# Attention with its value matmuls in bursts of two steps, and PSUM dealt as four banks of row maxima, three of scores and one of outputs

**Profiler page.** How to read it: one execution, slowest core, us unless ns; L and a number is a source line. 1 busy time by engine, 2 the same in 40 slices (tenths; PEclk the granted TensorE clock), 3 DMA queues, 4 the chain that set the end, 5 groups by cost and what they waited for, 6 DMA issues and landing times. The chain is left out here.

```text
span 671.0 us, 9824 instructions; the slowest of 8 cores (669.1 to 671.0 us)
## 1 busy us (share of the span) xinstructions
PE 631.1 (94%) x3224; PEld 299.3 (45%) x3224; DVE 568.1 (85%) x1066; ACT 431.9 (64%) x816; POOL 154.5 (23%) x215
## 2 busy tenths in 40 slices
PE   0598999999899999999999999999999999998997
PEld 0566767777655423323322233332332233355675
DVE  6988978897459999999999998999999994689784
ACT  3555456684663577777777788777777777843432
POOL 4465455541143500000100100001001010135421
PEclk9999999999999999999999999999999999999999
DMA  8200000000046440300301203003000000000001
GB/s 231 86 2 5 0 1 0 1 1 0 1 122 156 127 96 1 72 9 1 72 9 31 50 1 73 8 2 71 9 2 3 7 1 9 1 1 0 1 16 48
DMA packets 17955, 22.30 MB, mean 33 GB/s; under 512 B 4080, under 2 KB 15088, under 8 KB 17648
## 3 DMA queue, kind: packets, MB, share of 16 engines
q1 hardware_dynamic: 17904, 21.67, 12.9%
HBM read 14.75 MB, written 5.77 MB: 31 GB/s over the span
## 5 line engine op out<-in xcount | busy, mean ns | idle before, releaser
L1664 DVE TENSOR_REDUCE row_max<-ps 128x1 f32<-128x512 f32 x512 | 323.2, 682 | 24.8 <-PE ps L1795 24.2
L1795 PE MATMUL ps<-K,Q 96*128 96x512 bf16 x512 | 191.8, 382 | 1.4 <-issue 0.9
L1882 PE MATMUL ps<-Q,K 99*128 99x512 bf16 x512 | 169.8, 379 | 0.2 <-ACT V L1614 0.2
L1643 ACT ACTIVATE y<-ps 128x512 f32<-128x512 f32 x256 | 131.9, 603 | 37.4 <-PE ps L1882 37.0
L1643 ACT ACTIVATE yT<-ps 128x512 f32<-128x512 f32 x256 | 132.0, 602 | 37.2 <-PE ps L1882 35.9
L1215 PE MATMUL ps<-w_ffn,zT 128*128 128x352 f32 x384 | 118.3, 460 | 5.3 <-DVE h_f L1078 3.8
L1795 PEld LDWEIGHTS ps<-K,Q 96*128 96x128 bf16 x512 | 49.4, 97 | 152.8 <-DVE row_max L1664 88.4
L1215 PEld LDWEIGHTS ps<-w_ffn,zT 128*128 128x128 f32 x384 | 71.1, 190 | 41.5 <-issue 3.3
L1882 PEld LDWEIGHTS ps<-Q,K 99*128 99x128 bf16 x512 | 49.6, 98 | 54.0 <-ACT y L1643 5.4
L1804 PE MATMUL ps<-yT,V 128*32 128x512 f32 x512 | 68.2, 605 | 0.5 <-ACT yT L1643 0.5
L1804 PE MATMUL ps<-y,V 128*32 128x512 f32 x512 | 68.2, 605 | 0.0
(11 more groups left out here) (147 smaller groups left out, 656.2 us busy)
## 6 DMA issues: line engine op xcount, KB each, us to landing
k_parts<-qk_part SPq DMA_DIRECT2D x24, 128.0 KB
K<-k_parts SPq DMA_DIRECT2D x7, 384.0 KB, 5.0
x_res<-in_x SPq DMA_DIRECT2D x2, 1024.0 KB, 11.6
K<-k_parts SPq DMA_DIRECT2D x7, 256.0 KB, 6.1
q_parts<-qk_part SPq DMA_DIRECT2D x12, 128.0 KB
Q<-q_parts SPq DMA_DIRECT2D x16, 96.0 KB, 2.2
Q<-q_parts SPq DMA_DIRECT2D x16, 64.0 KB, 2.0
Q<-neg_turned SPq DMA_DIRECT2D x64, 1.5 KB
```

What stands on the lines that cost most here:

```text
L1643: nc.scalar.activation(probs[(DUO * n + c // 2) % PROBS][:, c % 2 * 512:(c % 2 + 1) * 512], ps_s[:, c], ACT.Exp, scale=float(DH) ** -0.5). ...
L1664: nc.vector.tensor_reduce(mx[:, r % SLOTS, kb, t:t + 1], ps_b[:, bank, :], AX.X, ALU.max).then_inc(bank_free, 1)
L1795: nc.tensor.matmul(ps_b[:, bank, :], Q[g % SLOTS][0:PRODUCTS, of * P:(of + 1) * P], K[g % SLOTS][0:PRODUCTS, at:at + 512], start=True, sto ...
L1882: nc.tensor.matmul(ps_s[:, c], K[g % SLOTS][:, e * S + kt * P:e * S + (kt + 1) * P], Q[g % SLOTS][:, at:at + 512], start=True, stop=True). ...
```

**Timings so far.**

| what | value |
|---|---|
| time, median of 3 runs | 698.49 us (673.91 to 721.05) |
| time of the profiled execution | 672.76 us |
| its span, slowest core | 671.0 us (all cores 669.1 to 671.0) |
| granted TensorE clock | 1.0 on every core |
| PE busy | 631.1 us, 94% |
| DVE busy | 568.1 us, 85% |
| ACT busy | 431.9 us, 64% |
| POOL busy | 154.5 us, 23% |

**Reference program.**

```python
x = x + 0.5 * ffn(layernorm(x), w_gate, w_up, w_down)       # fp4 quantised linears
x = x + attn(layernorm(x), w_qkv, w_out)
x = x + 0.5 * ffn(layernorm(x), w_gate, w_up, w_down)

def attn(x, w_qkv, w_out):                                   # x: 4 x 2048 x 256, float32
    q, k, v = split(einsum('bte,fe->btf', x, w_qkv), heads=16, dim=16)
    scores = einsum('bihd,bjhd->bhij', q, k) * 16 ** -0.5
    weights = softmax(scores)
    return einsum('btf,ef->bte', concat(einsum('bhij,bjhd->bhid', weights, v)), w_out)
```

**Change tried.** Row maxima get a ring of four banks (6, 7, 5, 3), scores a ring of three (0, 1, 2), outputs keep bank 4. A score matmul now waits for the exponential three scores back, where it waited for the one four back. The value matmuls of two steps are done together, behind every second step. The late projections of Q and K use bank 2 alone, where they used 2 and 3 in turn. Heads are projected into banks 5 and 6.

```diff
--- before.py
+++ after.py
@@ -1398,14 +1398,15 @@
 class Ring:
 
 
-    BANKS = 3
+    HOMES = (6, 7, 5, 3)
+    BANKS = len(HOMES)
 
     def __init__(self):
         self.n = 0
 
     def next(self):
         n, self.n = self.n, self.n + 1
-        return n, (n + 1) % self.BANKS
+        return n, self.HOMES[n % self.BANKS]
 
 
 def project_heads(nc, m, to, tile, alone):
@@ -1461,6 +1462,7 @@
 
     MAXIMA, SCORES, VALUES = "MSV"
     ORDER = "MSSMSMSMV"
+    BURST = 2
 
     LEAD_TURN = 2
 
@@ -1497,15 +1499,15 @@
 
 
         ps = m.ps
-        ps_s = ps[:, 0:4]
-        ps_o, ps_b = ps[:, 4], ps[:, 5:5 + Ring.BANKS]
-        ps_p = ps_b[:, 0:2].rearrange("p r (t d) -> p (r t) d", d=D)
-        ps_z = ps_b[:, 2, 0:D]
+        ps_s, SCORE_BANKS = ps[:, 0:3], 3
+        ps_o = ps[:, 4]
+        ps_p = ps[:, 5:7].rearrange("p r (t d) -> p (r t) d", d=D)
+        ps_z = ps[:, 7, 0:D]
         ps_T = ps[:, 0:4].rearrange("p (r k) t -> p r k t", k=KD)
         ps_v = ps[:, 0:2].rearrange("p r (j d) -> p r j d", j=2)
 
         def ps_job(n):
-            return ps[:, 4 + n % EARLY_BANKS] if early(n) else ps[:, 2 + n % 2]
+            return ps[:, 4 + n % EARLY_BANKS] if early(n) else ps[:, 2]
 
         qk_done, v_done, v_kept = sem("qk_done"), sem("v_done"), sem("v_kept")
         high, middle, low = sem("high_part"), sem("middle_part"), sem("low_part")
@@ -1640,7 +1642,7 @@
                             if n >= PROBS // DUO:
 
                                 act.wait_ge(pv_done, n + 1 - PROBS // DUO)
-                            nc.scalar.activation(probs[(DUO * n + c // 2) % PROBS][:, c % 2 * 512:(c % 2 + 1) * 512], ps_s[:, c], ACT.Exp,
+                            nc.scalar.activation(probs[(DUO * n + c // 2) % PROBS][:, c % 2 * 512:(c % 2 + 1) * 512], ps_s[:, (n * 4 + c) % SCORE_BANKS], ACT.Exp,
                                                  scale=float(DH) ** -0.5).then_inc(exped, 1)
                             if r >= 1 and (st, c) == COPY_AT:
                                 copy_out(nc, act, m, r - 1)
@@ -1661,7 +1663,7 @@
                     n, bank = ring.next()
                     t, kb = unit_of(r, k)
                     dve.wait_ge(bank_full, n + 1)
-                    nc.vector.tensor_reduce(mx[:, r % SLOTS, kb, t:t + 1], ps_b[:, bank, :], AX.X, ALU.max).then_inc(bank_free, 1)
+                    nc.vector.tensor_reduce(mx[:, r % SLOTS, kb, t:t + 1], ps[:, bank, :], AX.X, ALU.max).then_inc(bank_free, 1)
 
                 def minus_max(r):
 
@@ -1754,8 +1756,8 @@
 
                     if EARLY_BANKS <= n < EARLY:
                         pe.wait_ge(rested, n + 1 - EARLY_BANKS)
-                    if n >= EARLY + 2:
-                        pe.wait_ge(whole_kept, n - 1 - EARLY)
+                    if n >= EARLY + 1:
+                        pe.wait_ge(whole_kept, n - EARLY)
                     at = (of_k * GROUPS + f) * P
                     for k in range(KD):
                         last = nc.tensor.matmul(ps_job(n), m.w_qkvT[:, k, at:at + P], yT[:, i, k, :],
@@ -1792,7 +1794,7 @@
                     if n >= Ring.BANKS:
                         pe.wait_ge(bank_free, n + 1 - Ring.BANKS)
                     of, at = r % DUO * TILES + t, t // CHUNK * S + kb * 512
-                    nc.tensor.matmul(ps_b[:, bank, :], Q[g % SLOTS][0:PRODUCTS, of * P:(of + 1) * P],
+                    nc.tensor.matmul(ps[:, bank, :], Q[g % SLOTS][0:PRODUCTS, of * P:(of + 1) * P],
                                      K[g % SLOTS][0:PRODUCTS, at:at + 512], start=True, stop=True).then_inc(bank_full, 1)
 
                 def values(r, st):
@@ -1859,8 +1861,9 @@
                         for kind in ORDER:
                             if kind == VALUES:
 
-                                if r * STEPS + st >= 1:
-                                    values(*divmod(r * STEPS + st - 1, STEPS))
+                                n = r * STEPS + st
+                                for before in range(n - BURST, n) if n and n % BURST == 0 else ():
+                                    values(*divmod(before, STEPS))
                                 continue
                             c = count[kind]
                             count[kind] += 1
@@ -1875,17 +1878,19 @@
 
                                 pe.wait_ge(v_kept, V_PIECES - DUO + 1 + c)
                             e, kt = c % DUO, DUO * st + c // DUO
-                            if r * STEPS + st >= 1:
-
-                                pe.wait_ge(exped, (r * STEPS + st - 1) * 4 + c + 1)
+                            n = (r * STEPS + st) * 4 + c
+                            if n >= SCORE_BANKS:
+
+                                pe.wait_ge(exped, n + 1 - SCORE_BANKS)
                             at = (h * DUO + e) * 512
-                            nc.tensor.matmul(ps_s[:, c], K[g % SLOTS][:, e * S + kt * P:e * S + (kt + 1) * P],
+                            nc.tensor.matmul(ps_s[:, n % SCORE_BANKS], K[g % SLOTS][:, e * S + kt * P:e * S + (kt + 1) * P],
                                              Q[g % SLOTS][:, at:at + 512], start=True, stop=True).then_inc(scored, 1)
                         if (r, st) in HEADS_AT:
                             project_early(HEADS_AT.index((r, st)))
                         if (r, st) == LAST_AT:
                             project_last()
-                values(ROUNDS - 1, STEPS - 1)
+                for before in range(STEPS - BURST, STEPS):
+                    values(ROUNDS - 1, before)
                 front.turn(pe, 0, ps_z)
```

**Forecast.** The prediction took TensorE to set the pace, at 2.84 us a step. It summed 673 + 4 (plain pairs) + 7.5 (output copies) + 2 (last round) to about 686 us, between 667 and 702.

**Outcome.** Change in run time: +2.0%.

The changed kernel takes 1.95% longer: ratio to the kernel before 1.0195, 95% interval 1.0179 to 1.0212, 687.14 and 686.66 us against 673.91 and 674.23 us. These are the executions with a full clock on every core; the medians of all executions, 734.19 and 686.36 us, hold others in which one die ran at a lower clock, and are not compared. The profiled execution after took 687.14 us, its slowest core 684.9 us.

The account below looks back on a forecast made before the run.

Parts of the forecast that it names:

- plain pairs: Two steps without output copies: about 5.75 us forecast against 5.68, about 60 x 0.07 = 4 us lost.
- the output copies: Once a round ScalarE copies outputs for 1.16 us; with three banks scores feel about 0.5 us, 15 x 0.5 = 7.5 us.
- the last round: Round without maxima: a 1.9 us burst of values outlasts three banks of scores, about 2 us lost.
- the late pieces: Late projections of Q and K in one bank: should cost about nothing.
- The gain of a burst: One of two switches into and out of the value matmuls dropped: 0.15 us behind and 0.09 ahead, 0.24 for two steps.
- the distance of two exponentials: On ScalarE, one exponential follows another every 0.515 us, from four in 2.06 us, while each takes 0.60 us.
- The chain named: Through eight scores of two steps, the last waits for the fifth exponential: about 5.75 us against 5.68.
- the chain's own follow-up: Part of the two-step sum beside the exponentials and 1.9 us of values; given no number of its own.
- The longer burst ahead of the copies: Value burst at the round's output copies: the copies stand behind it, named with three banks for about 0.5 us a round.
- the 2.84 us a step: TensorE's pace where the change acts: one step in 2.84 us, repeated 128 times.
- The other side named: Score waits fit TensorE's slack, four maxima banks feed VectorE: 14 us gained, 659 us; faster by over 2% given 0.15.

**Why the prediction was right in its sum and wrong in three of its terms.**

The forecast was 686 us, 673 us and four losses that add up to 13.5: 4 us in plain pairs of steps (two steps with one burst of value matmuls and no output copy), 7.5 us at the output copies, 2 us in the last round, nothing for the late pieces. Measured were 687 us, and by the traces the loss is spread otherwise: nothing in plain pairs, about 9 us at the copies, 3.9 us in the last round. That the sum came out is luck: 4 us too much in one term made up for 1.7 and 1.9 us too little in two others. Only the nothing for the late pieces held (33.2 us for their stage before, 32.9 after).

**The main cause of the measured outcome is the missing fourth bank of scores: with three, the output copies on ScalarE stop TensorE once a round.** ScalarE spends 1.16 us a round copying the outputs. With four banks, the scores of a whole step may be written meanwhile. With three, the fourth score waits for the first exponential, which stands in ScalarE's queue behind the copies. The step with the copies then takes 3.52 us instead of 2.84, or, with bursts, its pair 6.34 us instead of 5.66. The deal of banks alone, values after every step, took 685.6 to 686.0 us against 673.5 to 674.1. With the whole change kept and the copies of 13 of the 16 rounds cut from 512 to 32 columns the kernel took 678.3 us: 8.9 us back, where 13 x 0.68 is 8.8. The Trainium skill, "PSUM — Partial Sum Buffer", section "Engine vs sequencer instructions", calls ScalarE's queue strictly first in, first out; the trace agrees, with an exponential at 420.47 us behind copies from 419.28 us though its score was started at 419.37, 1.10 us before; elsewhere 0.42 us lie between the two.

**The gain of a burst was sized rightly, and what eats it was named rightly.** The forecast took a switch into and out of the value matmuls as 0.24 us, spared once in two steps, and let scores that wait for exponentials eat it. With bursts, four score banks and halved row-maximum reductions two steps took 5.44 us against 5.68. The Trainium skill, "TensorEngine Tiling (Array Packing)", section "Key Properties", says that changing the tiling mode drains TensorE; the trace is in line with it: 16 value instructions take 1.86 us to the next matmul and 8 take 1.00, so the second eight add 0.86 and about 0.14 belongs to the way out.

**The step that failed for plain pairs is the distance of two exponentials, taken as 0.515 us and measured at 0.48.** The chain named was the right one: the last score of a pair waits for the fifth exponential. (This is read from the trace; no run changes that wait alone.) But 0.515 came from dividing 2.06 us by four, though those 2.06 us hold three distances and the whole 0.60 us of the last one. In the trace after, the first exponential starts at 402.83 us, 0.65 behind the pair's first matmul, the fifth 1.92 us later at 404.75, and the last score starts at 405.44: 3.26 us. Then 0.23 + 0.31 us lead to the values, and 1.86 us later the next pair begins: 5.66 us, where 5.75 was forecast. Four distances too long by 0.035 are 0.14 us of it. The other way went what lies around these waits, which the forecast called the chain's own follow-up and gave no number: its sum leaves 0.79 us for it, and the trace has 0.86 (0.23 ahead of the first score, 0.09 from bank to score, 0.54 behind). So close to a tie, 0.09 us a pair is 5 us in all: 4 us lost were forecast, nothing was lost.

**The copies were sized at 0.5 us a round, without a working, and cost 0.66.** The copies start 0.14 us behind the pair's first matmul, as soon as the burst's outputs stand, so the first exponential starts 1.33 us behind that matmul instead of 0.65: 0.68 us of the 1.16 are late, and all of it reaches the pair. Fourteen rounds are 9.2 us longer, 0.66 each. The effect of three banks and its place were forecast. The longer burst ahead of the copies, which it named beside them, has no part in the cost: with three score banks and no burst the fourteen rounds were 9.9 us longer.

**The last round was sized at 2 us and cost 3.9.** It has no maxima, so the 2.84 us a step that the forecast gives all 128 steps hold for 120; in this round ScalarE set the pace of the kernel before, without a gap but where the output projection stands between steps, at 1.97 us a step. The three views are the kernel before, the kernel after and the one with the deal alone; the last two show ScalarE idle behind the values:

```profile
585.26 1.04 PE L1882 MATMUL ps<-Q,K 99*128 99x512 bf16 x4
...
585.68 4.03 ACT L1643 ACTIVATE yT<-ps 128x512 f32<-128x512 f32 x8
...
587.22 1.04 PE L1882 MATMUL ps<-Q,K 99*128 99x512 bf16 x4
```

```profile
596.56 0.82 PE L1886 MATMUL ps<-Q,K 99*128 99x512 bf16 x3
596.99 2.07 ACT L1645 ACTIVATE y<-ps 128x512 f32<-128x512 f32 x4 [1.19 <-PE ps L1886]
...
601.78 0.82 PE L1886 MATMUL ps<-Q,K 99*128 99x512 bf16 x3
```

```profile
595.78 0.82 PE L1884 MATMUL ps<-Q,K 99*128 99x512 bf16 x3
596.20 2.07 ACT L1644 ACTIVATE y<-ps 128x512 f32<-128x512 f32 x4 [0.33 <-PE ps L1884]
...
598.17 0.82 PE L1884 MATMUL ps<-Q,K 99*128 99x512 bf16 x3
```

A pair takes 5.22 us instead of 3.94 in the whole change, three of them 3.8 us more, and a step 2.39 us with the deal alone. The last round was 20.0 us before, 22.6 with three score banks alone, 22.4 with bursts alone and 23.9 with both. The forecast had named the burst that outlasts three banks; here three banks cost 2.6 us without any burst, and the burst 1.3 on top. It is the only place in the whole change where the burst loses time.

**The other side named was that the 0.24 us come back whole, 659 us.** It needs both rings long enough. Eight banks less one for outputs leave seven: with four for scores and three for maxima the bursts alone took 692.1 us, with VectorE idle for 0.87 us before it gets the first maxima behind a burst; with three and four, 687. Even with VectorE's work halved, so that three maxima banks last, the kernel took 667.3 us, since the copies (0.40 us a round) and the last round (2.4 us) took back part. The same halving without bursts gave 671.1 us and left a step at 2.84 us, so the bursts account for 4.4 us.

**What to carry to other kernels.**

A burst on one engine has to be bridged by buffers on every other. Compare, for each consumer, the work that it still has when the burst starts with the time until its next bank is full: here 1.41 us against 2.29 for VectorE with three banks, and it was idle for 0.87. The size of the ring alone does not tell it, as three reductions take 1.9 us and the burst 1.86. Before taking a bank from a ring whose wait never shows in the profile, look for the rare work on its consumer (here 1.16 us of copies once a round) and for the stages in which the other work is missing. With three score banks a plain step still took 2.84 us, but the step with the copies 3.52, and a step of the last round 2.39 instead of 1.97. If a saving is 0.24 us in 5.68, both sides of the balance have to be summed to a few hundredths from start-to-start distances in the timeline.

**What the runs showed of the hardware that was not expected.**

Exponentials of 128x512 from PSUM follow each other every 0.48 to 0.49 us (four in 2.06 us, the last of them 0.60 long), but a bank becomes free only after the full 0.60: a chain from bank to bank pays both, one interval for each exponential in between and the whole duration of the last. A reduction over half the columns is not half as long: a single one takes 0.42 us for 256 columns, where the reductions were halved, and 0.69 us for 512.
